# Four of eight weight-quantization steps moved to an earlier place in VectorE's program, in a fused attention and ternary feed-forward kernel

### What is the reference?

```python
# x: (8, 4096, 1024) f32, W, weight: (1024, 1024) f32, b: (1024,)
def attn(x, W, b):
    f = jnp.einsum('bsd,hd->bsh', x, W) + b
    e = jnp.einsum('bih,bjh->bij', f, f) + distance_bias   # clip(|i-j|, 0, 10) * 0.01
    return jnp.einsum('bij,bjh->bih', softmax(e), f)

def ffn(x, weight):
    scale = jnp.maximum(jnp.mean(jnp.abs(weight)), 1e-5)
    w_ternary = jnp.clip(jnp.round(weight / scale), -1.0, 1.0)
    return jnp.einsum('bsi,oi->bso', x, w_ternary * scale)

x = x + attn(layernorm(x), W, b)
x = x + ffn(layernorm(x), weight)
```

### What does the change do?

Chunks 0 to 3 of the quantization are emitted directly behind `emit_qpre()`, ahead of the row maxima of the scores of strip 0. Chunks 4 to 7 keep their place behind `emit_exp(0)`. The operations and their operands are the same.

```diff
@@ -685,6 +685,8 @@
             nall += 1
         f_ready_ve = s_ve.v
         emit_qpre()
+        for c in range(4):
+            emit_quant_c(c)
 
         e_evac = {}
         e_mm_stop = {}
@@ -817,7 +819,7 @@
         emit_e_mms(0, h_waits=[e0_h0, f_ready_ve])
         emit_e_evacs(0)
         emit_exp(0)
-        for c in range(NH):
+        for c in range(4, NH):
             emit_quant_c(c)
 
         all_1c = c1_half0 + list(range(NSH, NST))
```

### Where does the old version spend its time?

How to read it: one execution, slowest core, us unless ns; L and a number is a source line. 1 busy time by engine, 2 the same in 40 slices (tenths; PEclk the granted TensorE clock), 3 DMA queues, 4 the chain that set the end, 5 groups by cost and what they waited for, 6 DMA issues and landing times.

```text
span 1315.3 us, 19556 instructions; the slowest of 8 cores (1309.7 to 1315.3 us)
## 1 busy us (share of the span) xinstructions
PE 1247.9 (95%) x7100; PEld 632.4 (48%) x7100; DVE 610.4 (46%) x945; ACT 446.0 (34%) x670; POOL 12.6 (1%) x29
## 2 busy tenths in 40 slices
PE   4999974899999999999999999999999999999986
PEld 3544432544444444444444444444444444444454
DVE  4666725544444444444444444444444444444442
ACT  5676651133333233222322333333333333333310
POOL 1000000000000000000000000000000000000000
PEclk9999995999999999999999999999999999999998
DMA  9644100000101100000001101110110110000000
GB/s 296 196 126 120 33 1 33 1 1 33 33 33 33 33 33 33 33 33 33 33 33 33 33 33 33 33 33 33 33 33 33 33 33 33 33 33 32 33 32 33
DMA packets 16254, 59.98 MB, mean 46 GB/s; under 512 B 1824, under 2 KB 1824, under 8 KB 16160
## 3 DMA queue, kind: packets, MB, share of 16 engines
q1 hardware_dynamic: 12096, 44.05, 10.2%
q0 software_dynamic: 2912, 10.49, 2.5%
q10 hardware_dynamic: 1152, 4.19, 1.0%
HBM read 41.95 MB, written 16.78 MB: 45 GB/s over the span
## 4 chain that ended last, share of the span: by engine, by line
PE 92%; DVE 3%; DMA 2%; issue 1%; ACT 1%; POOL 0%; DVEq 0%; ACTq 0%; POOLq 0%
PE pb L721 34%; PE pb L951 34%; PE pb L1020 8%; PE pb L576 8%; PE pbt L481 7%; DMA wtstage<-wt 2%; PE pb L336 1%; DVE wqT L114 1%; DVE f L114 1%; DVE stats L114 0%; DVE outbuf L114 0%; ACT lnbuf L114 0%; DVE lnbuf L114 0%; DVE pT L114 0%; ACT fT L114 0%
## 5 line engine op out<-in xcount | busy, mean ns | idle before, releaser
L721 PE MATMUL pb<-fT 128*128 128x512 bf16 x2048 | 468.1, 380 | 0.5 <-ACT fT L114 0.5
L951 PE MATMUL pb<-f,pT 128*128 128x512 bf16 x2048 | 447.2, 379 | 0.0
L951 PEld LDWEIGHTS pb<-f,pT 128*128 128x128 bf16 x2048 | 199.0, 98 | 234.1
L721 PEld LDWEIGHTS pb<-fT 128*128 128x128 bf16 x2048 | 195.6, 98 | 214.5 <-issue 2.3
L114 ACT COPY e<-pb 128x512 f32<-128x512 f32 x248 | 145.4, 586 | 198.1 <-PE pb L721 190.2
L114 ACT ACTIVATE p<-e,stats 128x4096 bf16<-128x4096 f32 x31 | 115.0, 3710 | 258.7 <-DVE stats L114 258.7
L114 DVE TENSOR_REDUCE stats<-e 128x1 f32<-128x512 f32 x248 | 170.1, 686 | 27.1 <-DVE stats L114 1.8
L114 DVE COPY pT<-pbt 128x1024 bf16<-128x1024 bf16 x128 | 88.5, 692 | 102.9 <-PE pbt L481 98.6
L1020 PE MATMUL pb<-wqT,ln2T 128*128 128x512 bf16 x512 | 115.7, 379 | 1.0 <-DVE ln2T L114 1.0
L114 DVE COPY ln2T<-pbt 128x1024 bf16<-128x1024 bf16 x32 | 22.1, 692 | 182.4 <-PE pbt L481 182.4
L481 PEld LDWEIGHTS pbt<-id,p 128*128 128x128 bf16 x992 | 66.3, 99 | 32.2 <-issue 3.6
(11 more groups left out here) (77 smaller groups left out, 578.7 us busy)
## 6 DMA issues: line engine op xcount, KB each, us to landing
xbuf<-x SPq DMA_DIRECT2D x42, 512.0 KB, 4.3
out<-outbuf SPq DMA_DIRECT2D x32, 512.0 KB, 2.9
out1a<-x SPq DMA_DIRECT2D x8, 512.0 KB, 3.8
xbuf<-x POOLq DMA_DIRECT2D x6, 512.0 KB, 4.0
outbuf<-x POOLq DMA_DIRECT2D x6, 512.0 KB, 3.9
wtstage<-wt ACTq DMA_DIRECT2D x4, 512.0 KB, 12.9
wtstage<-wt POOLq DMA_DIRECT2D x4, 512.0 KB, 17.6
wstage<-ft POOLq DMA_DIRECT2D x4, 512.0 KB, 26.2
```

Source lines behind the costliest of these rows:

```text
L721: return eng.matmul(pb[kb][:, 0:KW], fT[:, hc * S + s * P:hc * S + (s + 1) * P], fT[:, hc * S + h * HALF + kb * KW: hc * S + h * HALF + (k ...
L951: return eng.matmul(fw_ps[nb], pT_sb[:, jt * P:(jt + 1) * P], f_sb[:, jt * D + nb * 512: jt * D + (nb + 1) * 512], start=(jt == 0), stop=( ...
```

### How fast was the old version?

| | |
|---|---|
| time, median of 2 runs | 1315.71 us (1315.13 to 1316.29) |
| profiled execution, its own time | 1317.02 us |
| its span, slowest core (core 5) | 1315.3 us (all cores: 1309.7 to 1315.3) |
| TensorE matmul busy | 1247.9 us (95%) |
| VectorE busy | 610.4 us (46%) |
| ScalarE busy | 446.0 us (34%) |
| mean granted TensorE clock, core 5 | 0.981 |
| chain of work that ended last: PE / DVE / ACT | 92% / 3% / 1% |

### Did it help?

Run time went down by 0.68%.

| | before | after |
|---|---|---|
| time, median | 1316.77 us | 1307.75 us |
| ratio, after to before | | 0.9932, 95% interval 0.9919 to 0.9944 |
| span of the profiled execution, slowest core | 1315.3 us (core 5) | 1305.8 us (core 3) |
| TensorE matmul busy | 1247.9 us | 1247.8 us |
| VectorE busy | 610.4 us | 610.3 us |

The ratio makes the change worth 9.0 us (1316.77 x 0.0068; 7.4 to 10.7 us by its interval). No engine does less work. What went is idle time of TensorE. The two medians are over all 10 and 11 executions, while the ratios leave out those in which the cores of a die ran longer at a lower clock; the profiled execution with all chunks early was such a one (cores 0 to 3 at 0.957 to 0.969), so its rows are those of core 6, on the die at 0.990 to 0.991.

The account below looks back on a forecast made before the run. TensorE was taken to bound almost the whole kernel, except where the change acts, with quantization on VectorE on the path. 1315.7 - 4 x 2.25 = 1306.7 us; predicted 1306.5 us, range 1304.0 to 1309.0 us.

Parts of the forecast that it names:

- a share of VectorE on the path: At the VectorE copy that frees TensorE's PSUM window: it stands behind all eight quantization chunks, each costing 2.25 us.
- The sum of 4 x 2.25 = 9.0 us: At TensorE's restart after the pause: four chunks taken out bring it forward 2.25 us each, 9.0 us, nothing added.
- The hole: VectorE's idle 8.94 us between the thresholds and strip 0's first scores, where four chunks of 9.0 us would go.
- the overlap: Four chunks run 0.1 to 0.2 us into strip 0's scores; VectorE catches up before the last block.
- No later wait takes it back: From the first probability product on, TensorE is busy without a gap, so the 9.0 us stay gained.
- The clock: TensorE's clock after the restart, in the second sweep: may save 1.3 us or fall worse by a few us.
- The rival by which the clock would stay at half through the whole second sweep: Second sweep takes about 28 us instead of 15.24, kernel ends at 1319.4 us; no chance of its own given.

### Why was the prediction right?

**The cause.** The kernel became 9.0 us faster (1316.77 to 1307.75 us, ratio 0.9932 with an interval of 0.9919 to 0.9944) because four of the eight quantization chunks no longer stand in front of a VectorE copy that TensorE waits for. With 8, 6 and 4 chunks in front of that copy, TensorE waited 17.01, 12.49 and 7.99 us for it, and with none the wait was gone. The prediction said 1306.5 us with a range of 1304.0 to 1309.0. Most of the 1.25 us between the two lies in the start: the prediction went from 1315.7 us, the median of two executions, where 1316.8 us was now measured, and the gain that it forecast was 9.2 us.

**What bounds the stretch.** The prediction read a share of VectorE on the path although the page gives TensorE 92% of the chain: the f copy frees the PSUM window that the next transposes need, VectorE executes in program order, and so TensorE pays 2.25 us for each chunk. The copy's own input was no obstacle: before the change it began at 214.69, and the transposes that it copies ended at 189.54 (188.48 + 1.06). The sum of 4 x 2.25 = 9.0 us is what the wait lost (17.01 - 7.99 = 9.02 us). The Trainium skill says the same of the engine in "TensorE: Matmul & The Clock Gate", section "Architectural detail: the array is 16× 32×32, not 1× 128×128": VectorE's queue is strictly first in, first out. The trace agrees: the first copy of f begins 0.11 us behind the last chunk in front of it, before the change and after it (205.61 behind 205.50).

**It is the removal, not the early place.** With chunks 0 to 3 left where they were and chunks 4 to 7 moved behind the f copies, nothing is ready earlier, and the kernel took about 1306.3 us (ratio 0.9921, interval 0.9904 to 0.9937), the same as the change within the intervals. The early place matters only in that it costs nothing.

**The hole.** The prediction said that 9.0 us of chunks fit into 8.94 us of idle VectorE, and that the overlap would be caught up before the last of the eight maxima. The first maximum began 0.17 us later against the sweep, and the second was on time. The hole has an edge all the same: with all eight chunks placed early the exponential began 3.37 us later, and the kernel took about 1303.3 us where full hiding would have given about the 1299.2 us of the kernel with four chunks early and the other four behind the copies.

**No later wait takes it back.** The prediction said so because TensorE is busy without a gap from the first probability product on. From there to the end it was 1063.2 us before and 1063.0 us after. The reason holds but for the end: TensorE was busy for 1026.0 of the 1030 us from 250 to 1280 before the change, and for 25.1 of the last 36 us (25.6 after it).

**The clock, a spread and no cause.** The prediction allowed 1.3 us or a few more for the clock. On five of eight cores before and on seven after, the clock was back at 2.4 GHz when the second sweep began, which then took 13.76 to 13.98 us. On the others (three before, one after) it rose later, the sweep took 14.8 to 15.2 us, and the stretch was about 2 us longer (60.48 to 60.74 against 58.40 to 58.70 us before, 51.14 against at most 49.45 after). The cores without that delay gained 9.35 us by their medians (58.69 - 49.34), and the slowest core before and the slowest after, both with the delay, differ by 9.60 us, so the gain isn't the clock's. It does seem to set the spread of the measured time, although only one execution was traced: of the seven executions after the change that the ratio counts, the one in which every core had a mean clock of 0.988 or more took 1304.6 us, and the six in which at least one core had 0.984 to 0.986 took 1307.3 to 1307.8 us. The rival by which the clock would stay at half through the whole second sweep (1319.4 us) did not occur. The Trainium skill states in the same page, section "What's actually happening", that TensorE's array runs at 1.2 GHz when it was idle and at 2.4 GHz when it was busy. The trace agrees: 0.50 during the pause and in the first transposes behind it, 1.00 from 216 on, within the second sweep, on the slowest core after the change.

**What the sum left out.** From the two packs of transposes behind the first sweep to the restart the path became 9.38 us shorter (188.48 to 215.53, 27.05 us, before; 188.77 to 206.44, 17.67 us, after), not 9.02. The missing 0.36 us is a short idle time of VectorE that the prediction did not count, told in the last section. It is below what the measured time can show.

### What carries over to other kernels?

Where the busiest engine has a pause, look at what stands in program order in front of the one operation that ends it, and price each piece by its own duration on that engine. The most that this can bring is the distance between that operation and the end of its last real input, and less where another wait takes over before. Work that nobody needs yet can go to any place where its engine waits anyway, earlier or later: here the four chunks were worth 9 to 10 us in both, and with all eight out of the way the kernel took 1299.2 us. What a removal brings ends where the next engine takes over (7.55 of 9.0 us here), and a hole that is overfilled charges only what the work behind it can't catch up (3.37 of 9.1 us here).

### What did the runs show that was not expected?

VectorE has a short idle time with no cause that the trace names, and it moves with the program. Before the change it stands in front of the combined maximum of strip 0, on the path. Timeline of DVE, kernel before (core 5), then the same operation in the kernel after (core 3):

```profile
189.55 0.69 DVE L114 TENSOR_REDUCE stats<-outbuf 128x1 f32<-128x512 f32 x1 [1.04 <-ACT outbuf L114]
190.69 0.16 DVE L114 TENSOR_REDUCE stats<-stats 128x1 f32<-128x8 f32 x1 [0.46 <-DVE stats L114]
```

```profile
189.83 0.69 DVE L114 TENSOR_REDUCE stats<-outbuf 128x1 f32<-128x512 f32 x1 [1.04 <-ACT outbuf L114]
190.63 0.16 DVE L114 TENSOR_REDUCE stats<-stats 128x1 f32<-128x8 f32 x1
```

Behind the last maximum, 0.46 us pass before and 0.11 us after (190.63 - 189.83 - 0.69), on every core. With chunks 4 to 7 moved later and none earlier the 0.46 us stay there. With two chunks early a surplus of 0.35 us stands in front of the sixth maximum, where VectorE has slack (1.39 us instead of 1.04). With eight chunks early 0.46 us stand between the two operations of the seventh chunk:

```profile
182.03 0.75 DVE L114 TENSOR_SCALAR wqT<-wstage,stats 128x1024 bf16<-128x1024 f32 x1
183.24 1.28 DVE L114 SCALAR_TENSOR_TENSOR wqT<-wstage,stats,wqT 128x1024 bf16<-128x1024 f32 x1 [0.46 <-DVE wqT L114]
```

These three places would fit operations put in front pushing it to an earlier operation, as if it were tied to a place in VectorE's program and not to the operation. The change took it off the path, which fits the 0.36 us that came on top of the sum (the wait of TensorE for the exponentials is 7.97 us before and 7.61 after). What makes it was not tried, and stays open.
